# An eight-core attention and retention block: the sum for y(1) moved ahead of x1's statistics, class counts from one product ahead of the powers, and rotation of positions 2 and 3 together

### What is the reference?

```python
x = x + xattn(layernorm(x), ctx, mask)      # (4, 512, 512)
x = x + ffn(layernorm(x))

def xattn(input, weight, bias):             # both quantised to fp8 by their global maximum
    return einsum('bmk,bkn->bmn', fp8(input), fp8(weight)) + bias

def ffn(x, conv_w, Wq, Wk, Wv, Wg, router_w, Wout):
    x = transpose(x, (1, 0, 2))             # 512 rows, each a sequence of l = 4 positions
    x_prev = pad(x, one position)[:, :l]
    x = silu(x_prev * conv_w[:, 0] + x * conv_w[:, 1])          # "y" in the kernel
    q, k, v, g = silu(x @ Wq), x @ Wk, x @ Wv, x @ Wg           # 16 heads
    q, k = rotary(q), rotary(k)
    scores = softmax(einsum('bhld,hdr->bhlr', v, router_w))     # 2 routes
    onehot = one_hot(argmax(scores), 2)
    norm = 1 / cumsum(onehot, axis=2)       # where it is over 0: how many so far took this route
    q_exp = q * (scores * onehot) * norm ;  k_exp = k * onehot
    qk = einsum(q_exp, k_exp) * HDK ** -0.5 * tril
    o = einsum('bhlm,bhmd->bhld', qk, v)
    o = (o - mean(o)) / sqrt(var(o) + 1e-5)                     # per head
    return transpose((silu(g) * o) @ Wout, (1, 0, 2))
```

### Which lines change?

VectorE: the sum for y(1) moves ahead of x1(1)'s addition and statistics. The sum for y(2), until now two additions on GpSimd, is made on VectorE from the turned tile 1 and the scaled tile 0. The products of the dots are a function of their own. Positions 1 to 3 of q and k are rotated in one go, behind the weighing of positions 0 and 1, and the two head variances follow their products; the third variance stands ahead of the first two gates. GpSimd: the count of earlier positions of the same class is made from one product of the sign with the sum of the earlier signs, and all class counts stand ahead of all powers. ScalarE: evictions of centred Wv, taps and SiLUs take another order. TensorE: Q/K(1) is one block ahead of V(0); the gate products are no longer split; the centring products use other banks and stand behind the turn of x; fillers are fewer (17 for 19 in that stage); the output product is one block.

```diff
@@ -88,7 +88,7 @@
         centre = sb("centre", [P, K, P + BLOCK_H])
         angles = sb("angles", [P, 2, L, HALF_K])
         Wvc = sb("Wvc", [P, K, 2, VROW])
-        sign, count, share, prob = (sb(n, [P, L, HALF_H]) for n in ("sign", "count", "share", "prob"))
+        sign, count, share, prob, signs = (sb(n, [P, L, HALF_H]) for n in ("sign", "count", "share", "prob", "signs"))
         same, dot, coef = (sb(n, [P, PAIRS, HALF_H]) for n in ("same", "dot", "coef"))
         x1_half = sb("x1_half", [P, 2, HALF_V])
         osq = sb("osq", [P, L, HALF_H, HDV + 1])
@@ -134,7 +134,7 @@
         bank = [es.enter_context(nc.psum_tensor(f"bank{i}", [P, BANK], f32)) for i in range(8)]
         ps_amax_x, ps_amax_c = bank[2], bank[3]
         ps_xq = bank[6], bank[7]
-        ps_mask, ps_wv, ps_late = (bank[4], bank[5]), (bank[4], bank[5], bank[3], bank[6]), bank[3]
+        ps_mask, ps_wv = (bank[4], bank[5]), (bank[6], bank[4], bank[5], bank[3])
         ps_x, ps_t = (bank[0], bank[1]), (bank[2], bank[3])
         ps_qk, ps_v = (bank[0], bank[6], bank[0], bank[6]), (bank[4], bank[5], bank[4], bank[5])
         ps_g, ps_z = (bank[7], bank[7], bank[0], bank[2]), (bank[6], bank[3], bank[4], bank[5])
@@ -346,9 +348,9 @@
                                          scale=conv_taps[:, k, 1:2]).then_inc(s_y[0], 1)
 
             def conv_silu(l):
-                done = (0, 0, 0, 1)[l]
+                done = (0, 0, 1, 3)[l]
                 for part in range(Y_PARTS[l]):
-                    act.wait_ge(s_cv_pool if l == 2 else s_cv, done + part + 1)
+                    act.wait_ge(s_cv, done + part + 1)
                     at = slice(part * K // Y_PARTS[l], (part + 1) * K // Y_PARTS[l])
                     nc.scalar.activation(y[:, l // 2, at, side(l)], cv[:, l // 2, at, side(l)], ACT.Silu).then_inc(s_y[l], 1)
 
@@ -397,25 +399,24 @@
             take_wv(2)
             take_wv(3)
             ctx_z_round(3)
+            take_wv(4)
             nc.scalar.activation(silu_warm[:, :], mhalf[:, 0:1], ACT.Silu)
             first_silu()
             take_own(1)
             act.wait_ge(s_xqs, 1)
             scale_late()
-            take_wv(4)
-            take_wv(5)
-            take_wv(6)
-            take_wv(7)
             tap_here(1)
             tap_ahead(1)
             take_qk(0)
             conv_silu(1)
+            take_wv(5)
+            take_wv(6)
+            take_wv(7)
             tap_ahead(2)
+            take_qk(1)
             take_v(0)
-            take_qk(1)
-            tap_here(2)
+            conv_silu(2)
             tap_here(3)
-            conv_silu(2)
             take_v(1)
             conv_silu(3)
             probabilities(0)
@@ -577,7 +578,7 @@
                 nc.vector.tensor_scalar(ln2[:, t, 0:1], mv[:, t, 1:2], LN_EPS, None, ALU.add).then_inc(s_var2, 1)
 
             def normalise(t):
-                dve.wait_ge(s_rstd2, t + 1)
+                dve.wait_ge(s_rstd2[t], 1)
                 nc.vector.tensor_scalar(xn2[:, t, :], x1[:, t, :], mv[:, t, 0:1], ln2[:, t, 1:2],
                                         ALU.subtract, ALU.mult).then_inc(s_xn2, 1)
 
@@ -589,10 +590,15 @@
                     dve.wait_ge(s_ahead, K)
                     nc.vector.tensor_tensor(here, here, ahead[:, :, side(1)], ALU.add).then_inc(s_cv, 1)
                     return
-                dve.wait_ge(s_cm, 3 * K)
+                if l == 2:
+                    dve.wait_ge(s_xnT, 2)
+                    dve.wait_ge(s_ahead, 2 * K)
+                else:
+                    dve.wait_ge(s_cm, 2 * K)
                 for k in range(K):
                     ins = nc.vector.scalar_tensor_tensor(out=here[:, k, :], in0=blocks(ps_t[1])[:, k, side(2)],
-                                                         scalar=conv_taps[:, k, 0:1], in1=here[:, k, :],
+                                                         scalar=conv_taps[:, k, 3 - l:4 - l],
+                                                         in1=ahead[:, k, side(2)] if l == 2 else here[:, k, :],
                                                          op0=ALU.mult, op1=ALU.add)
                     if k % 2:
                         ins.then_inc(s_cv, 1)
@@ -621,15 +627,18 @@
                 at = slice(pairs(l).start + m, pairs(l).start + m + n)
                 return nc.vector.tensor_tensor(prods[:, at, :], a, q_at[l].unsqueeze(1).broadcast_to([P, n, HALF_K]), ALU.mult)
 
-            def dots(t):
+            def products(t):
 
                 dve.wait_ge(s_qe, 2 * t + 2)
                 if t == 0:
                     product(0, 0, raw[:, 0:1, :])
-                    link(product(1, 0, keys[:, 0:2, :], 2))
-                else:
-                    product(3, 0, keys, 3)
-                    link(nc.vector.tensor_tensor(prods[:, PAIRS - 1, :], raw[:, 3, :], k_at[3], ALU.mult))
+                    return product(1, 0, keys[:, 0:2, :], 2)
+                product(2, 0, keys, 3)
+                product(3, 0, keys, 3)
+                return nc.vector.tensor_tensor(prods[:, PAIRS - 1, :], raw[:, 3, :], k_at[3], ALU.mult)
+
+            def dots(t):
+
                 at = tile_pairs(t)
                 return nc.vector.tensor_reduce(dot[:, at, :], prods[:, at, :].rearrange("p m (h j) -> p m h j", j=HDK),
                                                AX, ALU.add)
@@ -716,29 +725,30 @@
             ctx_a_round(3, 1)
             ctx_c_round(2)
             ctx_c_round(3)
+            conv(1)
             add_x1(1)
             moments_x1(1)
-            conv(1)
             variance_x1(1)
             rotate(slice(0, 1), 1)
             normalise(1)
+            link(products(0))
+            conv(2)
             link(dots(0))
             conv(3)
             coefficients(0)
             weigh(0)
             weigh(1)
+            rotate(slice(1, 4), 4)
+            link(products(1))
             variance(0)
-            rotate(slice(1, 3), 3)
-            product(2, 0, keys, 3)
             variance(1)
-            rotate(slice(3, 4), 4)
             link(dots(1))
             coefficients(1)
             weigh(2)
             gated(0, 2)
+            variance(2)
             gate(0)
             gate(1)
-            variance(2)
             weigh(3)
             gated(2, 1)
             variance(3)
@@ -761,7 +771,7 @@
 
             def root(t):
                 pool.wait_ge(s_var2, t + 1)
-                nc.gpsimd.tensor_tensor(ln2[:, t, 1:2], ln2[:, t, 0:1], mhalf[:, 0:1], ALU.pow).then_inc(s_rstd2, 1)
+                nc.gpsimd.tensor_tensor(ln2[:, t, 1:2], ln2[:, t, 0:1], mhalf[:, 0:1], ALU.pow).then_inc(s_rstd2[t], 1)
 
 
             pool.wait_ge(s_consts, 16)
@@ -811,38 +821,28 @@
                 pool.wait_ge(s_hvar, l + 1)
                 nc.gpsimd.tensor_tensor(hroot[:, l, :], hvar[:, l, :], mhalf[:, :], ALU.pow).then_inc(s_hroot, 1)
 
-            def sum_taps(l, half):
-                at = slice(half * K // 2, (half + 1) * K // 2)
-                here = cv[:, l // 2, at, side(l)]
-                pool.wait_ge(s_ahead, 2 * K)
-                pool.wait_ge(s_cm, K + at.stop)
-                nc.gpsimd.tensor_tensor(here, here, ahead[:, at, side(l)], ALU.add).then_inc(s_cv_pool, 1)
-
             def winner(l):
 
                 at = slice(l, l + 1)
                 pool.wait_ge(s_ve, l + 1)
                 link(nc.gpsimd.tensor_scalar(routes(sign, at), v_routes(at), 0.0, -0.5, ALU.is_lt, ALU.add))
                 if l:
-                    first, n = pairs(l).start, l + 1
-                    link(nc.gpsimd.tensor_tensor(same[:, pairs(l), :], sign[:, 0:n, :],
-                                                 sign[:, at, :].broadcast_to([P, n, HALF_H]), ALU.mult))
-                    link(nc.gpsimd.tensor_scalar(same[:, pairs(l), :], same[:, pairs(l), :], 2.0, 0.5, ALU.mult, ALU.add))
-                    ins = nc.gpsimd.tensor_tensor(count[:, l, :], same[:, first, :], same[:, first + 1, :], ALU.add)
-                    for m in range(2, n):
-                        link(ins)
-                        ins = nc.gpsimd.tensor_tensor(count[:, l, :], count[:, l, :], same[:, first + m, :], ALU.add)
-                    ins.then_inc(s_same, 1)
+                    before = sign[:, 0, :] if l == 1 else signs[:, l - 1, :]
+                    link(nc.gpsimd.tensor_tensor(same[:, pairs(l), :], sign[:, 0:l + 1, :],
+                                                 sign[:, at, :].broadcast_to([P, l + 1, HALF_H]), ALU.mult))
+                    nc.gpsimd.tensor_scalar(same[:, pairs(l), :], same[:, pairs(l), :], 2.0, 0.5, ALU.mult, ALU.add)
+                    link(nc.gpsimd.tensor_tensor(count[:, l, :], sign[:, l, :], before, ALU.mult))
+                    nc.gpsimd.tensor_scalar(count[:, l, :], count[:, l, :], 2.0, 1.0 + l / 2, ALU.mult, ALU.add).then_inc(s_same, 1)
+                    if l < L - 1:
+                        link(nc.gpsimd.tensor_tensor(signs[:, l, :], sign[:, l, :], before, ALU.add))
 
             root(0)
             root(1)
```

(40 more changed lines are left out.)

### Where does the old version spend its time?

The page is one execution under the profiler, slowest core; times in us unless marked ns, Lnnn a source line. Parts: engine busy times, 40 slices in busy tenths (PEclk is TensorE's granted clock), DMA queues, the critical chain, the costliest instruction groups (busy, mean ns, idle before and its releaser), DMA issues.

```text
span 89.9 us, 1311 instructions; the slowest of 8 cores (88.5 to 89.9 us)
## 1 busy us (share of the span) xinstructions
PE 64.5 (72%) x428; PEld 36.2 (40%) x428; DVE 64.5 (72%) x136; ACT 51.1 (57%) x131; POOL 26.4 (29%) x56
## 2 busy tenths in 40 slices
PE   0059000079537686999999999996999699959970
PEld 0021000024112141775574667563877487403640
DVE  1003899999599999899977966807599869983330
ACT  2439579789389005999994895629651513411100
POOL 0019400970002815000004000303329790566000
PEclk9999999999999999999999999999999999999999
DMA  2899999999999899999710000121000000000221
GB/s 38 264 280 273 344 310 313 319 328 281 339 359 293 173 244 268 293 339 313 259 47 0 0 0 0 30 51 43 4 0 0 0 7 0 0 0 0 97 77 58
DMA packets 4072, 13.59 MB, mean 151 GB/s; under 512 B 481, under 2 KB 1121, under 8 KB 3681
## 3 DMA queue, kind: packets, MB, share of 16 engines
q1 hardware_dynamic: 3920, 13.37, 48.5%
q10 hardware_dynamic: 146, 0.15, 0.8%
HBM read 12.73 MB, written 0.52 MB: 147 GB/s over the span
## 4 chain that ended last, share of the span: by engine, by line
PE 25%; DVE 25%; DMA 20%; POOL 8%; ACT 7%; SPq 7%; issue 5%; DVEq 0%
DMA X<-in_x 20%; PE bank L922 6%; DVE cmax L468 5%; PE bank L1001 4%; SPq L202 4%; PE bank L864 4%; PE bank L940 3%; DVE X L656 3%; PE bank L879 3%; SPq L208 3%; POOL hroot L812 2%; PE bank L990 2%; ACT cv L332 2%; POOL ln L764 2%; ACT squares L278 2%
## 5 line engine op out<-in xcount | busy, mean ns | idle before, releaser
L864 PE MATMUL bank<-ident 128*128 128x512 bf16 x72 | 19.0, 405 | 12.7 <-DMA craw<-in_ctx 12.6
L864 PEld LDWEIGHTS bank<-ident 128*128 128x128 bf16 x72 | 6.9, 103 | 23.2 <-issue 13.3
L468 DVE TENSOR_REDUCE cmax<-craw 128x1 f32<-128x1024 f32 (+1 forms) x9 | 9.5, 1090 | 1.1 <-DMA craw<-in_ctx 1.1
L812 POOL TENSOR_TENSOR hroot<-hvar,mhalf 128x8 f32<-128x8 f32 x4 | 8.0, 2002 | 6.7 <-DVE hvar L671 6.7
L278 ACT ACTIVATE squares<-X,nmean 128x512 f32<-128x512 f32 x12 | 8.4, 714 | 1.6 <-DVE nmean L482 1.5
L476 DVE BATCH_NORM_STATS2 bst<-X 128x6 f32<-128x512 f32 x6 | 3.9, 684 | 7.4 <-DMA X<-in_x 7.4
L940 PE MATMUL bank<-Wqk,y 128*64 128x256 f32 x64 | 7.8, 384 | 0.9 <-ACT y L353 0.7
L315 ACT ACTIVATE ctx_z<-craw,sc 128x2048 fp8e4<-128x2048 f32 x4 | 8.0, 2007 | 0.0
L940 PE MATMUL bank<-Wg,y 128*64 128x256 f32 x64 | 7.5, 380 | 0.7 <-issue 0.7
L764 POOL TENSOR_TENSOR ln<-ln,mhalf 128x1 f32<-128x1 f32 x2 | 1.6, 808 | 20.9 <-DVE ln L577 20.9
L264 ACT ACTIVATE val<-X 128x512 f32<-128x512 f32 x8 | 5.0, 622 | 4.8 <-DMA X<-in_x 4.8
(11 more groups left out here) (123 smaller groups left out, 120.3 us busy)
## 6 DMA issues: line engine op xcount, KB each, us to landing
X<-in_x SPq DMA_DIRECT2D x8, 512.0 KB, 10.5
craw<-in_ctx SPq DMA_DIRECT2D x7, 512.0 KB, 18.6
X<-in_w_v_turned SPq DMA_DIRECT2D x2, 512.0 KB, 7.8
Wqk<-in_w_qk SPq DMA_DIRECT2D x1, 1024.0 KB, 11.6
Wg<-in_w_g SPq DMA_DIRECT2D x1, 1024.0 KB, 14.6
Wo<-in_w_o SPq DMA_DIRECT2D x1, 1024.0 KB, 16.3
craw<-in_ctx SPq DMA_DIRECT2D x2, 256.0 KB, 19.3
x_half<-x SPq DMA_DIRECT2D x4, 64.0 KB, 2.7
```

Of the source, the lines that this page charges most:

```text
L468: return nc.vector.tensor_reduce(cmax[:, h:h + 1], craw[:, min(h // 2, L - 1), at], AX, ALU.max, apply_absolute_value=True)
L812: nc.gpsimd.tensor_tensor(hroot[:, l, :], hvar[:, l, :], mhalf[:, :], ALU.pow).then_inc(s_hroot, 1)
L864: nc.tensor.matmul(bank_[:, :].rearrange("p (k n) -> p k n", k=K), ident16[:, :], ident16[:, :].unsqueeze(1).broadcast_to([P, K, P]), star ...
```

### How long did it take before?

| | |
|---|---|
| time before, median of 2 runs | 92.13 us (91.87 to 92.4) |
| the profiled execution: its own time, and its span | 91.73 us, 89.9 us |
| spans of the 8 cores | 88.5 to 89.9 us |
| granted TensorE clock, by core | 0.999 to 1.0 |
| busy share of the span: TensorE, VectorE, ScalarE, GpSimd | 72%, 72%, 57%, 29% |
| chain that ended last, by engine: PE, DVE, DMA, POOL, ACT | 25%, 25%, 20%, 8%, 7% |
| GpSimd's four powers of the head variances (L812) | 8.0 us busy, mean 2002 ns |

### What did the forecast say?

The prediction took the kernel to be bound by a chain through several engines. From 92.13 us it took 1.9 us off and added 0.2 us for later attention: 90.4 us, range 89.6 to 91.7.

### Faster or slower?

Change in run time: -0.98%.

The changed kernel took 90.95 us in the median (89.88 to 92.17, 17 runs) where the kernel before took 91.93 (90.95 to 92.85, 16 runs of it by now). The ratio is 0.9902, 95% interval 0.9862 to 0.9941: faster by 0.6 to 1.4%, about half of the 1.9% forecast. The profiled execution took 90.25 us, its spans were 86.6 to 88.5 us, and the granted clock of every core was 0.998 or more.

What follows compares the result with a forecast made beforehand.

Steps and rivals of the forecast that it cites:

- The sum for y(1) goes into idle time: VectorE, between moments and variance of x1's second tile: the 0.42 us sum fits idle time; x1's variance comes some 0.35 us sooner.
- Q/K(1) and V(0) fill TensorE up to the turn: TensorE after attention: y(1) is ready at about 54.7, so these products fill the time and V(1) follows the turn directly.
- Q/K(2) starts 1.8 us sooner: TensorE: with y(2) made straight from the turned tile, Q/K(2) starts near 60.8 instead of 62.61 us.
- VectorE waits about 0.9 us for Q/K(3) ahead of the joint rotation: VectorE before rotating positions 2 and 3: idle about 0.9 us until Q/K(3) is evicted, about 66.1 us.
- the coefficients come 1.8 us sooner: VectorE, positions 2 and 3: after rotation, products, variances and dots, coefficients start at about 70.9 us, 1.8 us sooner.
- Gate 3 and the last products come 1.7 to 2.0 us sooner: Kernel's end, VectorE and TensorE: gate 3 (82.48 before) and the last run of products (83.54) follow 1.7 to 2.0 us sooner.
- the attention 0.2 us later: TensorE's centring stage: the first product waits for the turned tile's eviction, ending at 40.03; attention comes 0.2 us later.
- the second term: The +0.2 us in the forecast sum: attention later because centring products wait for the turned tile's eviction.
- Counts ahead of the powers would give at most the 1.10 us: GpSimd's order: counts ahead of powers alone would remove at most VectorE's 1.10 us wait, since the dots then bind.
- Forecast -1.9 and +0.2: Whole kernel: 1.9 us gained and 0.2 us lost to later attention, from 92.13 to 90.4 us.
- The forecast's way to a slower kernel: TensorE at Q/K(1), ahead of V(0): ScalarE slips, TensorE stops, tile 1's turn is late; about 94.1 us; slower by over 2% 0.05.

### Why was the prediction right about the way and too high on the gain?

The forecast was 90.4 us, 1.7 us less than the 92.13 known then (2 runs); measured were 90.95 us against 91.93, ratio 0.990 (0.986 to 0.994), so by the ratio 0.9 us less. **The main cause of the gain is that VectorE no longer waits for the class counts: before the change it stood idle for 1.10 us with the dots of positions 2 and 3 done, now it does not wait at all. The main cause of the gain being small is the new order of the centring products, which starts the attention 0.51 us later.** The gains that follow are of the path behind VectorE's reduction to the context's maximum, from which times are counted on each core; start and end times of single instructions are those of the slowest core's trace. Of the 1.29 us that this path became shorter, 1.09 are that wait and 0.21 (rounding apart) come from the output product being one block, which is read from the traces and was not run alone.

The counts end 1.33 us sooner, and two parts of the change work on that. The v of position 2, from which GpSimd starts them, is evicted 1.19 us sooner (30.47 us behind the maximum, before 31.66), as y, Q/K and V run earlier on TensorE; and the first power no longer stands ahead of them. Without GpSimd's part (new counts, powers behind them) but with the first variance moved into idle time, the path was 1.35 us shorter than before the change and the ratio 0.984 (0.980 to 0.988). With GpSimd's part alone it was 0.60 us shorter, ratio 0.991 (0.986 to 0.996). So the earlier stream of y, Q/K and V, together with VectorE's order around the rotation, is the larger part. How much each of these two is worth was not run. With the whole change but the old centring order the path was 1.79 us shorter and the ratio 0.980 (0.977 to 0.984).

Point by point:

- *The sum for y(1) goes into idle time, Q/K(1) and V(0) fill TensorE up to the turn, and Q/K(2) starts 1.8 us sooner.* The way is right, the size a little high. Q/K(2) started 1.13 us sooner although the attention ahead of it started 0.51 us later: 1.64 us by its own means.
- *VectorE waits about 0.9 us for Q/K(3) ahead of the joint rotation, and the coefficients come 1.8 us sooner.* The wait was 0.89 us. The coefficients came 1.09 us sooner, or 1.60 us net of the late attention. Of these 1.60 us, 1.09 are the wait for the counts and 0.5 are dots that end sooner; the late attention took those 0.5 away, so that the dots ended 34.73 us behind the maximum, before 34.75. The joint rotation is a cost and no source of the gain: with positions 1 and 2 rotated in that wait, the coefficients came another 0.53 us sooner, though the end only 0.21 us, as TensorE's output products in one block, the turn of position 2 behind them and its eviction then bind.
- *Gate 3 and the last products come 1.7 to 2.0 us sooner, and the attention 0.2 us later.* Net of the late attention gate 3 came 1.59 us sooner, a little under the range, and the last products 1.80. The 0.21 us between them have no term in the forecast; they came from the output product in one block, behind which the turn of position 3 follows gate 3 at once (0.06 us, before 0.27). That the last products fell in the range owes something to that. **The step that failed is the size of the second term.** It measured 0.51 us. The wait was seen: the first centring product uses the bank from which the turned tile of x is evicted. But from the end of that eviction to the attention the forecast left 2.0 us (40.03 to 41.83 + 0.2), and it took 2.33 us (39.97 to 42.30). In the trace after the change the products began 0.14 us behind the eviction, three pieces took 1.43 us to the filler, the filler 0.21 and the fourth piece 0.55. In the trace before, a piece with products or fillers behind it had taken 0.45 us and the one ahead of the attention 0.54; four pieces of 0.45 us and a filler of 0.2 are just the 2.0 us. The forecast gives no working for its 0.2, so that it was sized in this way is a guess; what such a sum leaves out is the start behind the wait and the longer last piece. Putting that order back gave 0.50 of the 0.51 us back at the end: nothing behind it has slack for it.
- *Counts ahead of the powers would give at most the 1.10 us of VectorE's wait for them.* Right as a bound, and loose: alone in the kernel before this part gave 0.60 us, because VectorE still waited 0.26 us for the counts, and the dots moved 0.23 us back. Within the whole change the bound was nearly reached (1.09 us), with the earlier v helping. With the first power put back between the counts, and its variance put in VectorE's idle time, the end did not move at all; with the old count as well it came 0.06 us sooner. This does not say that the order of the powers is idle in the change as written: there the variance stands behind the rotation's products, and a power between the counts would make them end at about 75.2 us instead of 71.19, an estimate from the variance's end at 70.2, 1.67 us for the power and 3.4 us for the counts.
- *The sum.* Forecast -1.9 and +0.2, so -1.7 us. The traces say -1.80 and +0.51, so -1.29 us. Of the 0.4 us by which the forecast exceeded the traces, 0.3 are the mis-sized term. Another 0.4 us lie between the traces and the measured -0.9 us; the interval ends at -1.27 us. Which side is off stays open for the change itself, but in five of six variants the mean span of the undisturbed cores fell by what the path says, to 0.1 us. The time is that of the slowest of eight cores, and the moment at which a core has its loads and the context's maximum differed by up to 3 us between the cores of one profiled execution, so the median needs many runs to settle. That the time came inside the range is no proof of the 0.2 us.

The forecast's way to a slower kernel, TensorE stopping at Q/K(1) for want of y(1), did not come about, but narrowly: the attention ended at 55.19, y(1) was ready at 55.20 and Q/K(1) began at 55.34.

### What carries over to other kernels?

When a diff moves an instruction behind a buffer that another engine has to free, follow that engine's queue to the instruction that frees it, and add the start behind the wait as well as the work that now stands in a row behind it: here 0.5 us, over a quarter of what the rest gained. Two parts of a change that each remove the same wait don't add (0.60 us with one part alone, 1.35 without it and with a variance moved, 1.29 with everything), so take each away from the whole before calling either the cause, and mind what has to move with it. Where cores start a stage at different times, count from an event that the change doesn't touch: it showed a difference of 0.06 us between one execution of each kernel, with all eight cores agreeing, that run times with an interval 0.8% wide can't. Then look behind the last event of the path as well: the kernel that was 0.06 us ahead there had lost 0.3 us at the very end.

### What did the hardware show that was not expected?

**A power on GpSimd took longer where a two-input VectorE instruction was already running.** The same power of 128x8 elements took 1.67 us where it began with VectorE idle, 2.04 us where a two-input product of 0.68 us had begun 0.16 us before it, and 2.55 us in the kernel before, where a product of 1.22 us had. Timeline of VectorE in the kernel before:

```profile
77.17 1.22 DVE L656 TENSOR_TENSOR X<-craw,coef 128x1024 f32<-128x1024 f32 x1
```

and of GpSimd, where the second power began beside a two-input product that was nearly over:

```profile
77.33 2.55 POOL L812 TENSOR_TENSOR hroot<-hvar,mhalf 128x8 f32<-128x8 f32 x1 [3.11 <-DVE hvar L671]
80.63 1.75 POOL L812 TENSOR_TENSOR hroot<-hvar,mhalf 128x8 f32<-128x8 f32 x1 [0.74 <-DVE hvar L671]
```

The extra time, 0.88 us, is close to what was left of the product when the power began, 1.06 us. In the other two it was 0.37 of 0.52 us (the power of 2.04 us) and 0.08 of 0.25 us (that of 1.75). In the run with the power put back between the counts it began 0.40 us ahead of the joint rotation, also of two inputs, and took 1.67 us. The Trainium skill says in "SBUF — State Buffer", section "Who interferes with whom", that a VectorE instruction with two SBUF inputs contends with a GpSimd instruction that reads SBUF. These rows agree for GpSimd. It also says there that the order of issue decides who is blocked. No run here shows VectorE blocked by a power: the joint rotation that began 0.40 us behind the power's start took 0.96 us, as it did in the whole change, where no power ran.

**Two cores lost their clock for a moment.** In the run with the centring order put back, core 0's attention began 5.37 us behind the context's maximum, on the seven other cores 5.00 to 5.01. Its busy times by stretch of the trace (the granted clock is the column behind POOL):

```profile
30.00:34.00 4.00, 2.37 (x8) 1.12 (x9) 3.90 (x9) 0.00 (x0) 0.74 (x2) 0.80 0.98 290
34.00:36.00 2.00, 2.00 (x6) 0.71 (x5) 1.63 (x5) 1.48 (x3) 0.89 (x3) 0.55 0.92 315
36.00:38.00 2.00, 2.00 (x13) 1.33 (x12) 1.93 (x6) 1.94 (x3) 0.00 (x0) 1.00 0.96 307
```

0.55 means that the clock was at its lower level, 1.2 GHz, for most of 34 to 36 us. TensorE had been idle for 2.76 us before that, waiting for x's maximum; on core 1, idle for 1.65 us at the same place, it stayed at 2.4 GHz, and the twelve fillers that follow took 3.16 us there and 4.44 on core 0. In the run without GpSimd's part one core had the same fillers at 4.44 us (granted clock 0.61 and 0.53 in 32 to 34 and 34 to 36 us); TensorE had been idle for 2.04 us there. In the other profiled executions the longest wait at this place was 1.92 us, and the fillers took 3.16 to 3.17. The slow fillers stood in the way of the product for the context's maximum, which began 0.56 us behind its input on core 0 and 0.06 on core 1. With the 0.36 us behind the maximum this is the 0.9 us by which core 0 was the slowest of its execution.
